# Cutting sort operations to 1024 elements, and another set of list lengths, in a graph network's quantile aggregation

**Profiler page.** One profiled execution on the slowest core, in us unless ns is written; L12 is line 12 of the kernel. 1 busy time (PEld: TensorE's weight loads), 2 busy tenths in 40 slices (PEclk: granted clock), 3 DMA queues, 4 the chain that ended last, 5 costly groups with the idle time before them and its releaser, 6 DMA issues. The chain is left out here.

```text
span 3613.5 us, 16327 instructions
## 1 busy us (share of the span) xinstructions
PE 649.7 (18%) x2587; PEld 304.9 (8%) x2604; DVE 2525.0 (70%) x3665; ACT 539.9 (15%) x1087; POOL 1945.3 (54%) x1618
## 2 busy tenths in 40 slices
PE   5777777742000000000000000000000000000006
PEld 2333333311000000000000000000000000000004
DVE  5777777777779699800398888887777777665315
ACT  3555544422000000000000000000000000000001
POOL 0000000000787898777788888777776677773211
PEclk9988888877555555555555555555555555555555
DMA  2222222010111100000101111111111111111003
GB/s 101 79 78 78 78 78 78 32 30 16 35 20 26 28 10 14 6 7 7 20 15 25 31 24 32 27 34 38 27 37 32 37 28 36 37 39 15 16 13 70
DMA packets 122872, 129.84 MB, mean 36 GB/s; under 512 B 76486, under 2 KB 80896, under 8 KB 122434
## 3 DMA queue, kind: packets, MB, share of 16 engines
q0 software_dynamic: 54304, 62.73, 8.7%
q1 hardware_dynamic: 68130, 63.46, 5.5%
HBM read 102.68 MB, written 23.73 MB: 35 GB/s over the span
## 5 line engine op out<-in xcount | busy, mean ns | idle before, releaser
L974 DVE TENSOR_TENSOR slots<-slots 128x512 f32<-128x512 f32 (+16 forms) x889 | 941.8, 1107 | 16.4
L1204 POOL DMA_INDIRECT gathering_sa<-x_rows,nbr_sa x404 | 449.2, 1112 | 168.0 <-issue 163.4
L1204 POOL DMA_INDIRECT gathering_qa<-x_rows,nbr_qa x328 | 454.1, 1384 | 100.0 <-issue 96.7
L1204 POOL DMA_INDIRECT gathering_sb<-x_rows,nbr_sb x402 | 410.8, 1022 | 125.4 <-issue 123.9
L1204 POOL DMA_INDIRECT gathering_qb<-x_rows,nbr_qb x304 | 412.7, 1358 | 92.6 <-issue 86.8
L515 PE MATMUL wide_ps<-slots,z 128*64 128x512 f32 x768 | 374.6, 639 | 109.4 <-DVEq L611 94.3
L501 POOL TENSOR_TENSOR rstd<-var,power 128x8 f32<-128x8 f32 x8 | 13.1, 1636 | 688.9 <-DVEq L714 688.9
L1542 PE MATMUL resT_ps<-ident,res 128*64 128x128 f32 x64 | 13.4, 381 | 1608.9 <-DVEq L1602 1608.9
L951 DVE MAX8 found<-keys_q 128x8 f32<-128x1024 f16 x96 | 117.9, 1228 | 120.3 <-issue 106.9
L951 DVE MAX8 found<-keys_s 128x8 f32<-128x1024 f16 x102 | 125.2, 1228 | 105.8 <-issue 98.3
L1110 PE MATMUL join_ps<-narrow_agg,ident 128*32 128x16 f32 x8 | 0.6, 217 | 1068.6 <-DVEq L1314 1068.6
(11 more groups left out here) (232 smaller groups left out, 2054.9 us busy)
## 6 DMA issues: line engine op xcount, KB each, us to landing
slots<-in_adj SPq DMA_DIRECT2D x8, 4096.0 KB, 12.9
key_rows<-key_out SPq DMA_DIRECT2D x8, 2048.0 KB, 7.0
gathering_sa<-x_rows,nbr_sa POOLq DMA_INDIRECT x404, 2.5
gathering_sb<-x_rows,nbr_sb POOLq DMA_INDIRECT x402, 2.5
gathering_qa<-x_rows,nbr_qa POOLq DMA_INDIRECT x328, 2.6
gathering_qb<-x_rows,nbr_qb POOLq DMA_INDIRECT x304, 2.7
x_sb<-in_x SPq DMA_DIRECT2D x8, 256.0 KB, 3.4
xT_sb<-in_xT SPq DMA_DIRECT2D x8, 256.0 KB, 3.9
```

The lines of the kernel that those rows point to most:

```text
L974: ops.append(v.tensor_tensor(view(dst, window, to), view(src, window, -src_from), view(src, window, k - src_from), op))
L1204: pool.indirect_dma_start(st.gathering[part][:, at * width:(at + 1) * width], None, rows_of, bass.IndirectOffsetOnAxis(ap=st.nbr[part][:, ...
```

**Old kernel.**

| what | value |
|---|---|
| median of 3 runs | 3618.62 us (3617.69 to 3621.18) |
| the profiled execution, its span | 3615.49 us, 3613.5 us |
| VectorE (DVE) busy | 2525.0 us, 70%, 3665 instructions |
| GpSimd (POOL) busy | 1945.3 us, 54%, 1618 instructions |
| TensorE (PE) busy | 649.7 us, 18%, 2587 instructions |
| sort stages' minima and maxima (L974) between the two buffers | 889 operations, 941.8 us |
| sort stages' copies (L978) | 480 operations, 192.2 us |
| maxima of eight (L951) | 96 and 102 operations, 117.9 and 125.2 us, 1.23 us each |

**Reference program.**

```python
def reference(x, adj, ...):
    x = _layernorm(x + _L0_gnn_ref(x, adj, ...))          # Chebyshev layer, 4 orders
    x = _layernorm(x + _L1_gnn_ref(x, adj, mask, ...))
def _L1_gnn_ref(x, adj, mask, W1, b1, W2, b2):
    adj_d = _dilate_adj(adj, mask)                         # removes some neighbours of nodes with over 10
    agg = _weighted_nanquantile_agg(x, adj_d > 0)          # quantiles 0.25, 0.5, 0.75 with weights 0.25, 0.5, 0.25
    out = x + agg
    return (relu(out @ W1 + b1) @ W2 + b2) * mask
def _weighted_nanquantile_agg(x, valid):                   # x: (B,N,C), valid: (B,N,N)
    sv = sort(where(valid[..., None], x[:, None], big), axis=2)
    m = valid.sum(-1)
    for tau, wt in zip(TAUS, QWEIGHTS):
        pos = clip(tau * (m - 1), 0); lo, hi = floor(pos), ceil(pos); frac = pos - lo
        agg = agg + wt * (sv[lo] * (1 - frac) + sv[hi] * frac)
```

**Modification.** A minimum or maximum of a sort stage that spans over 1024 elements in a partition is issued as several operations of at most 1024, cut along blocks, runs or slots; copies are not cut. The levels become 9, 11, 13, 17, 20, 23, 28, 36, 60, 128 and 256 instead of 8, 10, 12, 16, 20, 24, 32, 40, 48, 64, 128 and 256, and those worked four at a time are 9, 11, 13 and 17 instead of 8, 10, 12, 16 and 20. With an odd capacity the first sort stage has a slot with no partner, which is copied. The first half of a gather is rounded to another even number.

```diff
--- before.py
+++ after.py
@@ -25,15 +25,16 @@
 
 
 
-FLOW = ((128, 1), (256, 4), (64, 1), (48, 1), (40, 1), (32, 1), (24, 1), (20, 1), (16, 1), (12, 1), (10, 1), (8, 1))
+FLOW = ((128, 1), (256, 4), (60, 1), (36, 1), (28, 1), (23, 1), (20, 1), (17, 1), (13, 1), (11, 1), (9, 1))
 RARE = ((512, 8), (1024, 8))
 LEVELS = FLOW + RARE
 TOGETHER = 4
-QUADS = slice(7, 12)
+QUADS = slice(7, 11)
 CAPS = sorted(cap for cap, _ in LEVELS)
 MAX_FLOW = max(cap for cap, _ in FLOW)
 FLOW_GROUPS = max(groups for _, groups in FLOW)
 FLOW_FLOATS = 128 * 64
+SHORT = 1024
 BLOCK = 64
 
 
@@ -968,11 +969,28 @@
                     return ap[:, :, :, (first - at) * width:(first - at + n) * width]
                 return ap[:, :, first * width:(first + n) * width]
 
+            def pieces(ap, window):
+
+                _, blocks, _, runs, _, n = window
+                many = -(-blocks * runs * n * width // SHORT)
+                if many == 1:
+                    return [ap]
+                if blocks >= many:
+                    each = -(-blocks // many)
+                    return [ap[:, at:min(at + each, blocks)] for at in range(0, blocks, each)]
+                if runs >= many:
+                    each = -(-runs // many)
+                    return [ap[:, :, at:min(at + each, runs)] for at in range(0, runs, each)]
+                each = -(-n // many) * width
+                cuts = [slice(at, min(at + each, n * width)) for at in range(0, n * width, each)]
+                return [ap[:, :, :, cut] if runs > 1 else ap[:, :, cut] for cut in cuts]
+
             ops = []
             for slots_, op, to in ((lows, ALU.min, 0), (highs, ALU.max, k)):
                 for window in windows(slots_):
-                    ops.append(v.tensor_tensor(view(dst, window, to), view(src, window, -src_from),
-                                               view(src, window, k - src_from), op))
+                    ops += [v.tensor_tensor(*three, op)
+                            for three in zip(*(pieces(ap, window) for ap in (
+                                view(dst, window, to), view(src, window, -src_from), view(src, window, k - src_from))))]
             for part in passing:
                 for window in windows(part):
                     ops.append(v.tensor_copy(view(dst, window, 0), view(src, window, -src_from)))
@@ -1006,7 +1024,7 @@
 
         def first_half(cap):
 
-            return 2 * ((cap + 2) // 4)
+            return 2 * ((cap + 3) // 4)
 
         @dataclass
         class Stream:
@@ -1046,13 +1064,13 @@
         singles = Stream("s", 1, tuple(range(len(FLOW))), MAX_FLOW, 0).place()
         STREAMS = (quads, singles)
 
-        found = csb("found", [P, MAX_FLOW], F32)
+        found = csb("found", [P, -(-MAX_FLOW // 8) * 8], F32)
         group_row = csb("group_row", [P, 1], F32)
         wt_tiles = csb("wt_tiles", [P, len(TAUS)], F32)
         narrow_agg = csb("narrow_agg", [P, C // FLOW_GROUPS], F32)
         part_row = csb("part_row", [P, 1], F32)
 
-        assert all(not cap % 2 and first_half(cap) * C // groups <= FLOW_FLOATS // 2 for cap, groups in FLOW)
+        assert all(first_half(cap) * C // groups <= FLOW_FLOATS // 2 for cap, groups in FLOW)
 
         def load_ends(eng, stream):
 
@@ -1281,7 +1299,7 @@
                     width = together * C // groups
                     half = first_half(cap)
                     stages, first, end = sort_plan(below(cap), cap)
-                    k, lows, highs, _ = stages[0]
+                    k, lows, highs, passing = stages[0]
                     ranges = ((0, half), (half, cap))
                     for part, (begun, landed, go) in enumerate(((st.begun_a, st.gathered_a, st.go_a),
                                                                 (st.begun_b, st.gathered_b, st.go_b))):
@@ -1289,8 +1307,9 @@
                         get(dve, begun)
                         dve.wait_ge(landed, 16 * together * (high - low))
                         mine = [[i for i in part_ if low <= i < high] for part_ in (lows, highs)]
+                        mine.append([[i for i in part_ if low <= i < high] for part_ in passing])
                         done(hand_over(st, part),
-                             *emit_stage(v, st.gathering[part], slots[0], width, k, *mine, [], src_from=low))
+                             *emit_stage(v, st.gathering[part], slots[0], width, k, *mine, src_from=low))
                         dve.sem_inc(go, 1)
                     src, dst = emit_sort(v, done, slots[0], slots[1], width, stages[1:])
                     get(dve, st.weights_ready)
```

**Effect.** Faster: a run takes 2.6% less time than it did.

The kernel after takes 3523.75 us (median, 3519.38 to 3528.35) against 3618.15 us (3617.52 to 3621.18): a ratio of 0.9735, 95% interval 0.9723 to 0.9748, some 94 us less. The profiled execution has a span of 3516.5 us against 3613.5 us.

The account below looks back on a forecast made before the run. GpSimd was taken to bound the kernel from about 960 to 3200 us. Cheaper gathers (-125 us) and fewer (-60 us) gain it 185 us, of which VectorE lets some 120 through: 3500 us, within 3400 to 3610.

Parts of the forecast that it names:

- GpSimd sets the pace: From about 960 to 3200 us: GpSimd, not VectorE, bounds the kernel, filling 199.7 of 200 us in a window.
- 250 us of waiting for long lists: Time in which VectorE was taken to have nothing to do while the longest lists are gathered: 250 us.
- The stretch of the gathers: Gathers slowed beside long VectorE operations, about 375 us; shorter operations were to take a third away, about -125 us.
- The gathers saved: New list lengths were to leave 1330 to 1450 gathers, not 1438; 50 fewer at 1.24 us, -60 us.
- VectorE's added work: On VectorE: search rounds +60 us, cut operations +45 us, copies and stages for the new lengths +65 us; 170 us together.
- An added operation of the cut: In VectorE's sort: some 300 more operations at 0.15 us each, +45 us.
- The gain through GpSimd: GpSimd gains 185 us from shorter and fewer gathers; only some 120 us come through, as VectorE becomes the limit.
- its own sum: VectorE's work of about 1970 us plus 250 us idle makes 2220 us, against about 2380 us now.
- The forecast way to a slower kernel: Length-17 stages and uncut copies cost VectorE 300 us, not 170, gathers stretched as before: about 3680 us; slower 0.13.

**Why the time was right and the reason was not.**

**The main cause.** The new lengths leave 15 single tiles instead of 17, beside 13 tiles of four in both. Rounds take one of each, so the single tiles beyond the thirteenth stand alone in a tail at the end. A tile there costs more in pauses than in work, and its pauses are longer than in the rounds: in the kernel before 13.7 to 17.9 us before its search and 13.5 to 16.2 us before its sort, against 2.4 to 5.8 us and 6.0 to 11.5 us for a single tile in the rounds. With the new lengths alone, uncut, the kernel took 3537 us against 3625 us, and of the 76 us by which its profiled execution was shorter 67 us lay in that tail, with VectorE's work in it only 3 us less. When two empty single tiles were added to the kernel after, it took 3641 us in place of 3524 us: two tiles are worth more than the whole gain of 94 us.

**"GpSimd sets the pace" was wrong.** The prediction took GpSimd for the limit from 960 to 3200 us, because in a window of 200 us its work and the 0.30 us before each instruction filled 199.7 us. With the cut alone the gathers took 104 us less and the time fell by 0.16%. With 87 us more work on VectorE the kernel before became 71 us longer. GpSimd was full and not the limit: VectorE's round was as long, and once the two longest lists were gathered the last gather of each half of a tile had been issued 9 to 108 us before VectorE took it. The sum that failed is VectorE's: the prediction gave it 1800 us of work and 250 us of waiting for long lists, and took the rest of its idle time for waiting on GpSimd. In the trace it is 1791 us of work from 900 us up to the last single tile, 304 us of waits for gathers, and 436 us of pauses at the jumps from one level's code to another's, 2531 of 2592 us. In a pause of 16.2 us that was looked at closely the gathered rows had already landed, and the core moved nothing but six packets of instructions.

**The stretch of the gathers was right in size and wrong in worth.** The gathers took 375 us longer than undisturbed ones would, and a third of that was forecast to go; with the cut alone 104 us went. It counts only where VectorE does wait for gathers, at the two longest lists. There an indirect DMA beside operations of 4096 elements took 4.26 us, and beside cut ones 0.95 to 1.96 us; the cut saved 61 us of this stretch. The rounds behind it gave most of that back: with the cut alone they were 45 us longer, 11 us of it work and the rest pauses, while the packets of instructions in them rose from 262 to 284. The Trainium skill, "GPSIMD Engine Reference", section "Specifications", says that GpSimd's way to SBUF is shared with VectorE, with contention from instructions that have two SBUF inputs or run in a two-port mode. The trace agrees: beside the search for a maximum, with one input, a gather took 0.94 us.

**The gathers saved were under-counted, and cheap.** 50 fewer gathers were forecast and there are 76. As GpSimd isn't the limit outside the long lists, their number is worth little: the lengths alone shortened the rounds, where most gathers are, by 10 us.

**VectorE's added work was over-counted.** 170 us were forecast; from 900 us on its work rose from 1849.9 to 1900.1 us. The search has 16 more maxima and 19 more replacements, 43 us in place of 60. An added operation of the cut costs 0.07 us and not 0.15, a price that the prediction took from no row: with the lengths alone the minima and maxima between the buffers take 925.4 us in 985 operations, with the cut 942.7 us in 1234. Lengths just above a power of two cost 28 us of copies, but their networks are smaller: 925.4 us against 941.8 us before.

**Why the forecast of 3500 us still came within 24 us.** Two errors met. The gain through GpSimd, which wasn't there, was put at 185 us and cut to 120 us because VectorE would limit it (its own sum, 2380 us now and 2220 us then, would have let 160 us through). The gain that was there, the shorter tail, was in no term. So that the number came so close is luck. The forecast way to a slower kernel, 300 us of extra stages and copies, did not come.

**What stays open.** That VectorE's pauses are not waits for gathers is shown by the times at which the gathers were issued. That they come from loading instructions is shown by counts that move with them, and not by a change: pauses before a single tile's sort hold 3 packets of instructions at 8.4 us and 6 at 16.2 us, and the packets of a whole execution are 431 before, 464 with the cut alone, 359 with the lengths alone and 387 after. The packets are not told apart by engine, and no kernel was run whose code alone differed. Two single tiles added to the kernel after cost 56.5 us each, while the last two of the kernel before took 43.0 and 37.8 us, so that experiment gives the direction and not the exact size. The stretch after the aggregation varied between 122 and 135 us from kernel to kernel, and its part in small differences is not explained.

**What to carry to other kernels.**

An engine that is full in a window need not be the limit: add a known amount of work to the other engine, or look whether its idle time ends with data that came late, before you credit a saving to the full one. In a kernel that branches by level, count the tiles that stand alone at the end and the pauses at each jump as costs of their own. Cutting long operations so that another engine gets through is worth it where someone waits for that engine; elsewhere it only lengthens the code: cut for the two longest lists alone, the kernel took 3503 us, with every list cut 3524 us.

**What the runs showed of the hardware.**

VectorE's pauses around a jump between levels were 1 to 21 us long, up to 39 us for the last, and took 436 us of the kernel before; in one of 16.2 us six packets of instructions were loaded one after the other, 2.7 us of pause for each. A gather issued by GpSimd took 0.94 us undisturbed and up to 4.83 us beside VectorE's sort operations of the kernel before; operations cut to 1024 elements still left 1.96 us. The change cut the sort stages only: beside the product of the sorted slots and their weights, one operation of 5248 elements and 5.62 us, a gather of the kernel after took 5.61 us. Cutting four operations of up to 4096 elements into twelve made them 13.84 us long in place of 13.29 us.
